# A mixture-of-experts block on eight cores: where the second expert's first weights stand in the transfer queue, which PSUM slot two blocks of transposed rows take, and when a unit's last values run

## The chip, the cores and the metric

The kernel runs on the 8 cores of one Trainium2 chip, one batch row of 2048 tokens on each core, with no traffic between the cores. The metric is the device time of one execution in microseconds (us), which is that of the slowest core. Three runs of the kernel before gave 1058.23, 1059.45 and 1062.76 us, so its median is 1059.45 us. All rows of the trace come from one further execution of 1057.41 us; its slowest core (core 6) spans 1055.8 us from its first to its last instruction, and 1.6 us lie outside that span.

## The reference

```python
xn = layernorm(x)                                   # [8, 2048, 1024], one batch row per core
out = x + attention(xn) + ffn(xn)                   # ffn itself adds xn once more

def attention(h):                                   # 8 heads of 128 + 32, low-rank q and kv of width 32
    c_q, c_kv = h @ W_DQ + b_DQ, h @ W_DKV + b_DKV
    q = concat(c_q @ W_UQ + b_UQ, c_q @ W_QR + b_QR)
    k = concat(c_kv @ W_UK + b_UK, h @ W_KR + b_KR)
    a = softmax(q @ k.T / sqrt(160))
    return (a @ (c_kv @ W_UV + b_UV)) @ W_O + b_O

def ffn(x):                                         # 8 experts, width 2048, 2 experts for each token
    gates = sinkhorn((x @ router_w.T + router_b) / max(temperature, 0.1), 3 iterations)
    w, idx = top_k(gates, 2);  w = w / (sum(w) + 1e-8)
    expert_e(x) = (relu(x @ wg[e]) * (x @ wp[e])) @ wo[e]
    return x + sum over the two experts of w * expert_idx(x)
```

## The kernel before, in words

**Stages.** A first stage (until about 125 us) normalises the rows, projects them to width 32, computes the gates and makes for each expert a list of its tokens: at most 544, held as four tiles of 128 rows and one of 32. It also writes `x` plus the feed-forward's own input to the output array `y` in HBM. Then the eight experts run one after the other, and the results are added to rows of `y`.

**One expert `e` on TensorE** (the loop at L872). Sixteen up groups `ft`, each 16 matmuls of 128x512 (`up`, L812: eight for the gate, eight for the product), then `down` for the five row tiles in the order `JORD = (0, 4, 1, 2, 3)`: four of 32 matmuls (L845), and the small tile 4, second in order, by `down_rest` (L860). `up_rest` (L822) after `ft` 7 and 15 treats the 32 rows beyond 512. Between the up groups stands attention: "unit" `u` (512 queries, 4 heads) is spread over the up groups of expert `u-1`, with two `scores` and the `values` of the key tile before in each group (L690, L692, L704). Unit 1 has only ten key tiles left in expert 0; units 2 to 7 have all sixteen in experts 1 to 6, so that `values(u, 15)` is left over after `ft` 15. Between the down tiles stand the transposes of the next expert's rows (`x_tile`, L802): `XAT = ((0, 1), (), (2, 3), (4,), ())` puts tiles 0 and 1 behind the first down tile.

**PSUM.** Slots 0 to 2 (two banks each) are handed out by `plan()` to every use in program order, the one whose last use is longest ago first; slot 3 holds a unit's sums. `freed()` names the semaphore that shows a use's slot free, and `take()` (L651) makes TensorE wait for it. A down tile's slot is free when VectorE has added it to its rows in `s_yg` (`add_expert`, L1229), and that needs the rows of `y` to be there.

**Transfers.** GpSimd issues, in its program's order, all weights (`load_w`, L415 for `wg` and `wp`, L425 for `wexp`: twelve chunks to an expert, converted on the way, 1 MB each as written), the gathers of an expert's rows (`gather_x`, L436), the gathers of the rows of `y` to add to (`gather_y`, L448) and the scatters back (`scatter_y`, L459). All of these are on one software queue (q0). SyncE issues on another queue: for experts 1, 3, 5 and 7 it loads four tiles of `y` when all of the last expert's scatters have landed (L358), VectorE adds the attention output to them (`add_projection`, L1244, behind up groups 5 and 6), and SyncE stores them (L362). Weights go to a ring of twelve buffers: chunks 0 to 3 of an expert are free to load when the `up_rest` of `ft` 7 of the expert before has run, 4 to 7 when that of `ft` 15 has, 8 to 11 when its last down tile has.

For expert 0 the rows of `y` can be gathered only late, since their buffer holds the attention's output weights until `out_weights` (after `ft` 11) has used them; for the other experts they are gathered earlier or between the up groups 1 to 5 or 10 to 14.

Of the kernel before, what the change touches and what calls it, by code (L numbers as in the profile page):

```python
# [21 lines left out]
E = 8  # L22
# [41 lines left out]
def gate_steps(n):  # L64
    out = []
    for it in range(3):
        for nm, o in GPOS.items():
            if it == 0 and nm == "A2":
                o = GPOS["A1"]
            if n == it * GLEN + o:  # L70
                out.append((nm, it))
    if n == A5POS:
        out.append(("A5", 0))
    if n == RKPOS:
        out.append(("RK", 0))
    if n == LSPOS:
        out.append(("LS", 0))
    return out
# [27 lines left out]
def key_tiles(e):  # L106

    if e not in UNIT_OF:
        return []
    return list(range(K1 if e == 0 else 0, 16))  # L110


def next_unit(e):

    return UNIT_OF.get(e + 1)


def projected(e, ft):

    if e % 2 == 0 or ft not in YFT:  # L120
        return []
    i = 4 * (e // 2) + 2 * YFT.index(ft)
    return [i, i + 1]


def plan():

    where, before, last, order = {}, {}, {}, [0, 1, 2, 3]

    def use(u, allowed):  # L130
        k = [x for x in order if x in allowed][0]
        order.remove(k)
        order.append(k)
        where[u], before[u], last[k] = k, last.get(k), u

    use(("Q", 0), (0, 1, 2))
    for n in range(16 + K1):
        if n % 16 == 0:
            use(("U", n // 16), (3,))
        for n2 in (2 * n, 2 * n + 1):  # L140
            use(("S", n2), (0, 1, 2))
            for nm, it in gate_steps(n2):
                if nm[0] == "P" or nm in ("RK", "LS"):
                    use((nm, it), (0, 1, 2))
        if n == LSPOS // 2:
            use(("Q", 1), (0, 1, 2))
    for j in range(5):
        use(("X", 0, j), (0, 1, 2))
    for e in range(E):
        u = UNIT_OF.get(e)  # L150
        kts = key_tiles(e)
        if u is not None and e >= 1:
            use(("U", u), (3,))
        for ft in range(16):

            g, p = ("G", e, ft), ("P", e, ft)
            use(p, (0, 1, 2))
            where[g], before[g] = where[p], before[p]
            if before[p] is not None and before[p][0] == "P":
                before[g] = ("G",) + before[p][1:]  # L160
            if ft < len(kts):
                for p in range(2):
                    use(("S", 32 * u + 2 * kts[ft] + p), (0, 1, 2))
            if ft % 8 == 7:
                use(("R", e, ft // 8), (0, 1, 2))
            if e == 0 and ft in WFT:
                use(("W", WFT.index(ft)), (0, 1, 2))
            for i in projected(e, ft):
                use(("Y", i), (0, 1, 2))
        for q in range(5):  # L170
            use(("O", e, q), (0, 1, 2))
            if q == 0:
                use(("H", e), (0, 1, 2))
            if q == 2 and next_unit(e) is not None:
                use(("Q", next_unit(e)), (0, 1, 2))
            if e + 1 < E:
                for j in XAT[q]:
                    use(("X", e + 1, j), (0, 1, 2, 3) if q >= 2 else (0, 1, 2))
    return where, before


# [38 lines left out]
def build_nc(T):  # L220
    NT = T // 128
    NB = T // 512
    WHERE, BEFORE = plan()

    nc = bass.Bass("TRN2", target_bir_lowering=False)
# [12 lines left out]
    with contextlib.ExitStack() as stack:  # L238
# [159 lines left out]
        def _(g):  # L398
# [29 lines left out]
            def gather_x(e, j):  # L428
                if j == 0 and e >= 1:
                    g.wait_ge(m["t_x"], 5 * e)  # L430
                    g.wait_ge(m["v_wl"], 2 * e)
                if j == 0 and e >= 2:
                    g.wait_ge(m["v_ea"], 5 * (e - 2) + 2)
                r = 128 if j < 4 else 32
                off = bass.IndirectOffsetOnAxis(ap=S["lst"][0:r, 5 * e + j:5 * e + j + 1], axis=0)
                g.indirect_dma_start(out=xsb[0:r, j, :].bitcast(I32), out_offset=None, in_=dxn, in_offset=off  # L436
                                     ).then_inc(m["xs"], 16)
# [66 lines left out]
            for e in range(E):  # L504
                xft, yft = (GFT[1], GFT[0]) if e in (2, 4, 6) else GFT
                if e == 0:

                    yft = (11, 12, 13, 14, 15)
                for ft in range(16):
                    if ft == 8 and e + 1 < E:  # L510
                        for i in range(4):
                            load_w(e + 1, i)
                    if e == 0 and ft == 11:
                        g.wait_ge(m["t_wp"], 3)
                        g.wait_ge(m["v_ls"], 3)
                    if ft in xft and e + 1 < E:
                        g.wait_ge(m["t_g"], 16 * e + ft)
                        gather_x(e + 1, xft.index(ft))
                    if ft in yft:
                        g.wait_ge(m["t_g"], 16 * e + ft)  # L520
                        gather_y(e, yft.index(ft))
                if e + 1 < E:
                    for i in range(4, 8):
                        load_w(e + 1, i)
                for q in range(5):
                    scatter_y(e, q)
                if e + 1 < E:
                    for i in range(8, NW):
                        load_w(e + 1, i)
# [3 lines left out]
            with g.If(bad > 0):  # L533
# [6 lines left out]
                for b in range(E * 4):  # L540
                    e = b // 4
# [27 lines left out]
        def _(t):  # L569
# [125 lines left out]
            def values(u, kt):  # L695
                n = 16 * u + kt
                t.wait_ge(m["s_ex"], 2 * n + 2)
                if kt == 0:
                    take(("U", u))
                    if u == 0:  # L700
                        t.wait_ge(m["v_tm"], 2 * NB)
                for b, w in ((6, S["ckt"][:, kt, :]), (7, S["onesb"][:, 0:32])):
                    for j in range(4):
                        mm = t.matmul(pb[32 * j:32 * j + 32, b * 512:(b + 1) * 512], w,  # L704
                                      S["Eb"][:, (2 * n + j // 2) % 4, (j % 2) * 512:(j % 2 + 1) * 512],
                                      start=(kt == 0), stop=(kt == 15))
                mm.then_inc(m["t_pv"], 1)
# [108 lines left out]
            def up_rest(e, hf):  # L816

                k = take(("R", e, hf))
                for c in range(8):
                    for g4 in range(4):  # L820
                        wt = ring[:, 4 * hf + 2 * (g4 // 2) + c // 4, :].rearrange("p (c f) -> p c f", c=4)
                        mm = t.matmul(pb[32 * g4:32 * g4 + 32, 2 * k * 512:(2 * k + 1) * 512], S["xT"][:, c, TC:CAP],  # L822
                                      wt[:, c % 4, (g4 % 2) * 512:(g4 % 2 + 1) * 512], start=(c == 0), stop=(c == 7))
                mm.then_inc(m["t_r"], 1)
# [47 lines left out]
            for e in range(E):  # L872
                u = UNIT_OF.get(e)
                kts = key_tiles(e)
                t.wait_ge(m["v_x"], 5 * (e + 1))
                for ft in range(16):
                    up(e, ft, 0, "G", "t_g")
                    up(e, ft, 1, "P", "t_p")
                    if ft < len(kts):
                        scores(u, kts[ft], 0)  # L880
                        scores(u, kts[ft], 1)
                    if 0 < ft <= len(kts):
                        values(u, kts[ft - 1])
                    if ft % 8 == 7:
                        up_rest(e, ft // 8)
                    if e == 0 and ft in WFT:
                        out_weights(WFT.index(ft))
                    for i in projected(e, ft):
                        out_proj(i)
                for q in range(5):  # L890
                    if JORD[q] == 4:
                        down_rest(e, q)
                    else:
                        down(e, q)
                    if q == 0 and len(kts) == 16:
                        values(u, 15)
                    if q == 2 and next_unit(e) is not None:
                        q_proj(next_unit(e))
                    if e + 1 < E:
                        for j in XAT[q]:  # L900
                            x_tile(e + 1, j)
                    elif q == 0:
                        range_flag()
# [725 lines left out]
```

## Time and profile before

| | |
|---|---|
| median of the three runs | 1059.45 us (1058.23 to 1062.76) |
| profiled execution | 1057.41 us |
| its spans, core by core | 1040.4 to 1055.8 us (core 6) |
| TensorE busy on core 6 | 987.3 us, 94% |
| VectorE, ScalarE, GpSimd busy | 33%, 36%, 21% |
| chain that ended last | TensorE 83%, DMA 8%, VectorE 4% |
| of it, the gather of `y` rows (`s_yg<-y,s_lst`) | 4% |
| software queue q0 | 76.2% of the 16 DMA engines' time |
| the queue of SyncE (q1) | 11.1% |

Busy shares say how much of the span an engine had an instruction in flight; the chain says which work, followed back from the last instruction, nothing else could have hidden. TensorE is near its whole span, and the DMA engines are near saturation in most of the 40 slices of the page, so a stage has to be looked at by itself to see which of the two it waits for. Names such as `s_ring` (the weight ring), `s_yg` (rows of `y`), `s_moe` (hidden values and the gathered rows) and `s_xT` (transposed rows) are the program's own.

### The profile page before, as it was taken

Reading aid. Unit: us, or ns where it says so; the run is one execution under the profiler, and the core shown is the slowest. Engines: PE = TensorE matmul, PEld = TensorE weight load, DVE = VectorE, ACT = ScalarE, POOL = GpSimd, SP = SyncE. Lnnn points to the kernel's source line nnn. Section 1 sums busy time; section 2 is a strip of 40 time slices with the busy share of each in tenths; the row PEclk is TensorE's granted clock in tenths of the full one; section 3 lists DMA queues with packets and bytes.
Section 4 is the critical chain, followed back from the end, with each engine's and each line's share of the span. In section 5 each row is a group of like instructions: output and inputs, shape, how many; then the busy total and the mean of one; then the engine's idle time right before and its main releaser. Section 6 shows DMA issues by size and latency. Waiting matters only on the chain.

```text
span 1055.8 us, 16843 instructions; the slowest of 8 cores (1040.4 to 1055.8 us)
## 1 busy us (share of the span) xinstructions
PE 987.3 (94%) x6283; PEld 408.9 (39%) x6283; DVE 348.8 (33%) x554; ACT 382.5 (36%) x472; POOL 219.5 (21%) x245
## 2 busy tenths in 40 slices
PE   6777799929999999999999999999999999999996
PEld 3432333414333443344333433344334433344442
DVE  5945412206131441135221611153312511162231
ACT  3767645100445125531444045512453055401110
POOL 4320511111311230212112131123021122111111
PEclk6999799969999999999999999999999999999999
DMA  9699599999799969967999979887998899698921
GB/s 261 207 230 240 120 155 161 182 188 196 170 225 190 165 156 209 168 105 177 185 230 194 184 143 189 165 131 171 217 199 185 166 167 188 125 195 173 217 68 64
DMA packets 79159, 186.38 MB, mean 177 GB/s; under 512 B 7615, under 2 KB 7871, under 8 KB 79039
## 3 DMA queue, kind: packets, MB, share of 16 engines
q0 software_dynamic: 65056, 146.72, 76.2%
q1 hardware_dynamic: 11952, 38.44, 11.1%
q8 instruction: 55, 0.90, 0.3%
q10 hardware_dynamic: 2064, 0.07, 0.1%
q14 instruction: 32, 0.26, 0.1%
HBM read 250.44 MB, written 38.86 MB: 274 GB/s over the span
## 4 chain that ended last, share of the span: by engine, by line
PE 83%; DMA 8%; DVE 4%; issue 2%; ACT 1%; POOL 0%; SPq 0%; DVEq 0%; POOLq 0%; ACTq 0%
PE psum L812 42%; PE psum L845 21%; PE psum L690 6%; PE psum L704 5%; DMA s_yg<-y,s_lst 4%; PE psum L822 3%; PE psum L802 2%; DMA s_ring<-x 2%; PE psum L860 2%; PE psum L714 1%; DMA xn_rows<-s_wr 1%; DVE s_bst L1022 1%; DVE s_yg L1229 1%; DMA y<-s_ring 1%; PE psum L721 0%
## 5 line engine op out<-in xcount | busy, mean ns | idle before, releaser
L812 PE MATMUL psum<-s_xT,s_ring 128*128 128x512 bf16 x2048 | 463.1, 380 | 0.8 <-DVE s_xT L1312 0.8
L1492 ACT ACTIVATE s_Eb<-psum 128x1024 bf16<-128x1024 f32 x256 | 248.2, 1023 | 157.5 <-PE psum L692 156.1
L812 PEld LDWEIGHTS psum<-s_xT,s_ring 128*128 128x128 bf16 x2048 | 192.0, 98 | 261.8 <-issue 46.0
L1358 DVE TENSOR_TENSOR s_moe<-s_rl,psum 128x512 bf16<-128x512 bf16 x128 | 88.1, 688 | 439.6 <-PE psum L812 434.7
L845 PE MATMUL psum<-s_ring,s_moe 128*128 128x512 bf16 x1024 | 227.4, 379 | 0.0
L1538 ACT ACTIVATE s_rl<-psum 128x512 bf16<-128x512 f32 x128 | 76.4, 597 | 329.7 <-PE psum L812 329.6
L845 PEld LDWEIGHTS psum<-s_ring,s_moe 128*128 128x128 bf16 x1024 | 97.5, 98 | 120.0 <-issue 7.2
L690 PE MATMUL psum<-s_qt,s_P 64*128 64x512 bf16 x256 | 81.7, 394 | 2.0 <-DVE s_qt L1200 1.8
L692 PE MATMUL psum<-s_qt,s_kk 64*128 64x512 bf16 x256 | 81.9, 394 | 0.0
L1229 DVE SCALAR_TENSOR_TENSOR s_yg<-psum,s_wl,s_yg 128x1024 f32<-128x1024 f32 x32 | 41.0, 1282 | 113.2 <-PE psum L845 91.6
L459 POOL DMA_INDIRECT y<-s_yg,s_lsts x32 | 31.6, 989 | 214.1 <-DVE s_yg L1229 177.5
L415 POOL DMA_DIRECT2D s_ring<-wg x32 | 25.5, 804 | 222.0 <-PE psum L822 219.7
L436 POOL DMA_INDIRECT s_moe<-xn_rows,s_lst x40 | 38.5, 962 | 116.8 <-PE psum L812 102.8
L448 POOL DMA_INDIRECT s_yg<-y,s_lst x32 | 30.7, 961 | 141.2 <-PE psum L812 80.4
L704 PE MATMUL psum<-s_Eb,s_ckt 128*32 128x512 bf16 x512 | 52.4, 399 | 4.9 <-ACT s_Eb L1492 4.1
L704 PE MATMUL psum<-s_Eb,s_cb 128*32 128x512 bf16 x512 | 51.2, 389 | 0.0
L802 PE MATMUL psum<-s_cb,s_moe 128*128 128x128 bf16 (+1 forms) x320 | 26.7, 233 | 23.8 <-DVE s_yg L1229 22.4
L1552 ACT ACTIVATE s_moe<-psum 64x1024 f32<-64x1024 f32 x8 | 8.2, 1021 | 105.9 <-PE psum L860 105.9
L690 PEld LDWEIGHTS psum<-s_qt,s_P 64*128 64x128 bf16 x256 | 15.2, 94 | 60.7 <-issue 60.5
L572 PE MATMUL psum<-s_un 128*128 128x512 bf16 x113 | 35.2, 446 | 2.2 <-POOL s_un L399 1.8
L802 PEld LDWEIGHTS psum<-s_cb,s_moe 128*128 128x128 bf16 (+1 forms) x320 | 23.4, 152 | 33.7 <-issue 33.3
L704 PEld LDWEIGHTS psum<-s_Eb,s_ckt 128*32 128x32 bf16 x512 | 13.4, 93 | 59.2 <-issue 59.0
(187 smaller groups left out, 590.2 us busy)
## 6 DMA issues: line engine op xcount, KB each, us to landing
s_ring<-wg POOLq DMA_DIRECT2D x32, 1024.0 KB, 19.2
s_ring<-wp POOLq DMA_DIRECT2D x32, 1024.0 KB, 27.8
s_ring<-wexp POOLq DMA_DIRECT2D x32, 1024.0 KB, 26.1
s_ring<-x SPq DMA_DIRECT2D x16, 512.0 KB, 12.7
y<-s_ring SPq DMA_DIRECT2D x16, 512.0 KB, 18.2
s_yg<-y SPq DMA_DIRECT2D x16, 512.0 KB, 14.6
y<-s_yg SPq DMA_DIRECT2D x16, 512.0 KB, 9.0
xn_rows<-s_moe SPq DMA_DIRECT2D x16, 256.0 KB, 19.1
```

The costliest lines, as they stand in the source:

```text
L436: g.indirect_dma_start(out=xsb[0:r, j, :].bitcast(I32), out_offset=None, in_=dxn, in_offset=off).then_inc(m["xs"], 16)
L572: t.matmul(bank(b), warm[:, 0:128], warm[:, 128:640], start=True, stop=True)
L690: t.matmul(bank(2 * k), S["P96"][0:64, kt * 128:(kt + 1) * 128], S["qt"][0:64, u % 2, p, :], start=True, stop=True)
L692: t.matmul(bank(2 * k + 1), S["kk2"][64:128, kt * 128:(kt + 1) * 128], S["qt"][64:128, u % 2, p, :], start=True, stop=True).then_inc(m["t_ ...
L704: mm = t.matmul(pb[32 * j:32 * j + 32, b * 512:(b + 1) * 512], w, S["Eb"][:, (2 * n + j // 2) % 4, (j % 2) * 512:(j % 2 + 1) * 512], start ...
L802: mm = t.transpose(bankb(2 * k)[:, c * 128:c * 128 + r], xsb[0:r, j, c:D:8], S["eyeb"][0:r, 0:r])
L812: mm = t.matmul(bank(2 * k + i), wt[:, c % 4, (ft % 8) * 128:(ft % 8 + 1) * 128], S["xT"][:, c, 0:TC], start=(c == 0), stop=(c == 7))
L845: mm = t.matmul(pb[:, (2 * k + dh) * 512:(2 * k + dh + 1) * 512], hT[:, f, j * 128:(j + 1) * 128], wt[:, f % 4, dh * 512:(dh + 1) * 512], ...
L1229: v.scalar_tensor_tensor(yg[j], ps, S["wl"][:, e % 2, j:j + 1], yg[j], ALU.mult, ALU.add).then_inc(m["v_ea"], 1)
L1358: v.tensor_tensor(hT[:, ft, 0:TC], S["rl"][:, n % 2, :], bank(2 * k + 1), ALU.mult).then_inc(m["v_h"], 1)
L1492: s.activation(out=S["Eb"][:, n2 % 4, :], in_=slot(WHERE[("S", n2)]), func=AF.Exp, scale=SC).then_inc(m["s_ex"], 1)
L1538: s.activation(out=S["rl"][:, n % 2, :], in_=bank(2 * k), func=AF.Relu).then_inc(m["s_relu"], 1)
```

## The change

Three edits. (1) GpSimd issues the second expert's chunks 0 to 3 behind the five gathers of the first expert's `y` rows instead of at `ft` 8; for the other experts nothing is moved. (2) In `plan()` a tile of transposed rows no longer takes the slot of the down tile just before it. (3) `values(u, 15)` stands behind the `up_rest` of `ft` 15 instead of behind the first down tile. The slot numbers of most later uses change with (2).

```diff
@@ plan() @@
-                    use(("X", e + 1, j), (0, 1, 2, 3) if q >= 2 else (0, 1, 2))
+                    use(("X", e + 1, j), [k for k in ((0, 1, 2, 3) if q >= 2 else (0, 1, 2)) if k != where[("O", e, q)]])
@@ gpsimd @@
-                    if ft == 8 and e + 1 < E:
+                    if ft == 8 and 1 <= e < E - 1:
                         for i in range(4):
                             load_w(e + 1, i)
...
                 if e + 1 < E:
-                    for i in range(4, 8):
+                    for i in range(0 if e == 0 else 4, 8):
                         load_w(e + 1, i)
@@ tensor @@
                     if ft % 8 == 7:
                         up_rest(e, ft // 8)
+                    if ft == 15 and len(kts) == 16:
+                        values(u, 15)
...
                         down(e, q)
-                    if q == 0 and len(kts) == 16:
-                        values(u, 15)
```

GpSimd's order in expert 0, before: L436 are the gathers of expert 1's rows, L415 its chunks 0 to 3 and then 4 to 7, L448 the gathers of expert 0's `y` rows, L459 its scatters.

```order
L436 DMA s_moe<-xn_rows,s_lst 32x520
L415 DMA s_ring<-wg 128x4x1024 x2
L415 DMA s_ring<-wp 128x4x1024 x2
L448 DMA s_yg<-y,s_lst 128x1024
L448 DMA s_moe<-y,s_lst 32x1024
L448 DMA s_yg<-y,s_lst 128x1024 x3
L415 DMA s_ring<-wg 128x4x1024 x2
L415 DMA s_ring<-wp 128x4x1024 x2
L459 DMA y<-s_yg,s_lsts 2048x1024
```

And the same place after, where each line number is larger by one:

```order
L437 DMA s_moe<-xn_rows,s_lst 32x520
L449 DMA s_yg<-y,s_lst 128x1024
L449 DMA s_moe<-y,s_lst 32x1024
L449 DMA s_yg<-y,s_lst 128x1024 x3
L416 DMA s_ring<-wg 128x4x1024 x2
L416 DMA s_ring<-wp 128x4x1024 x2
L416 DMA s_ring<-wg 128x4x1024 x2
L416 DMA s_ring<-wp 128x4x1024 x2
L460 DMA y<-s_yg,s_lsts 2048x1024
```

Four loads have moved from ahead of the five gathers to behind them, so that all eight loads of expert 1's up weights stand in one row.

TensorE between the first and the second down tile of expert 1, before: L845 is the first down tile's last matmul pair, L704 `values(2, 15)`, L802 the transposes of tiles 0 and 1, L860 the second down tile.

```order
L845 MATMUL psum<-s_ring,s_moe 128x512
L704 MATMUL psum<-s_Eb,s_ckt 32x512 [waits sem_s_ex]
L704 MATMUL psum<-s_Eb,s_ckt 32x512 x3
L704 MATMUL psum<-s_Eb,s_cb 32x512 x4
L802 MATMUL psum<-s_cb,s_moe 128x128 [waits sem_v_rr,sem_xs]
L802 MATMUL psum<-s_cb,s_moe 128x128 x7
L802 MATMUL psum<-s_cb,s_moe 128x128 [waits sem_v_ea]
L802 MATMUL psum<-s_cb,s_moe 128x128 x7
L860 MATMUL psum<-s_ring,s_moe 32x512 [waits sem_v_hr]
```

And after, with line numbers larger by two:

```order
L847 MATMUL psum<-s_ring,s_moe 128x512
L804 MATMUL psum<-s_cb,s_moe 128x128 [waits sem_v_rr,sem_xs]
L804 MATMUL psum<-s_cb,s_moe 128x128 x7
L804 MATMUL psum<-s_cb,s_moe 128x128 [waits sem_v_hr]
L804 MATMUL psum<-s_cb,s_moe 128x128 x7
L862 MATMUL psum<-s_ring,s_moe 32x512 [waits sem_v_ea,sem_v_hr]
```

The wait for VectorE's addition (`v_ea`) has moved from the second block of transposes to the second down tile, and the eight value matmuls are gone from here. In expert 0 the same place reads the same but for L704, which it never had.

## Rows read from the trace of the kernel before

**Rows 1.** Span and mean granted TensorE clock, core by core.
```profile
core 0: 1055.3 us, clock 0.975
...
core 5: 1052.1 us, clock 0.977
core 6: 1055.8 us, clock 0.969
```

**Rows 2.** Timeline, core 6: start us, us, engine, line, operation [idle before <- releaser].
```profile
195.59 1.02 POOL L448 DMA_INDIRECT s_yg<-y,s_lst  x1 [18.81 <-PE psum L736]
...
217.48 0.66 PE L802 MATMUL psum<-s_cb,s_moe 128*128 128x128 bf16 x8
236.22 1.28 DVE L1229 SCALAR_TENSOR_TENSOR s_yg<-psum,s_wl,s_yg 128x1024 f32<-128x1024 f32 x1 [21.50 <-DMA s_yg<-y,s_lst]
...
237.65 1.05 PE L802 MATMUL psum<-s_cb,s_moe 128*128 128x128 bf16 x8 [19.52 <-DVE s_yg L1229]
...
238.63 3.60 PE L860 MATMUL psum<-s_ring,s_moe 128*32 128x512 bf16 x32
...
265.43 3.62 PE L812 MATMUL psum<-s_xT,s_ring 128*128 128x512 bf16 x16
```

**Rows 3.** TensorE's waits, 200 to 250 us: total, times, longest; cores 0 and 5.
```profile
PE psum L802 <- DVE s_yg L1229: 16.6, 1, 16.6
...
PE psum L802 <- DVE s_yg L1229: 13.5, 1, 13.5
```

**Rows 4.** Windows, core 6: stretch, its us, busy per engine, PEclk, DMA share, GB/s.
```profile
222.00:242.00 20.00, 4.35 (x40) 1.92 (x40) 3.88 (x7) 0.00 (x0) 0.00 (x0) 0.50 1.04 205
255.00:275.00 20.00, 20.00 (x106) 8.61 (x105) 7.29 (x9) 4.56 (x6) 7.07 (x8) 1.00 0.57 145
264.00:269.00 5.00, 5.00 (x26) 2.10 (x26) 1.28 (x1) 0.60 (x1) 1.03 (x2) 1.00 0.10 42
```

**Rows 5.** The same view of core 0.
```profile
255.00:275.00 20.00, 20.00 (x107) 8.56 (x105) 6.52 (x9) 5.08 (x6) 7.07 (x8) 1.00 0.61 154
264.00:269.00 5.00, 5.00 (x26) 2.01 (x25) 1.91 (x2) 0.91 (x2) 1.82 (x3) 1.00 0.19 74
```

**Rows 6.** Landing, core 6: wp issued 176.0, y 204.2, wp 213.3 us.
```profile
DMA to landing us min/median/max: 58.1/58.1/58.1
...
DMA to landing us min/median/max: 38.0/38.0/38.0
...
DMA to landing us min/median/max: 50.8/50.8/50.8
```

**Rows 7.** Timeline, core 6, expert 1's first down tile's end.
```profile
355.45 1.28 DVE L1229 SCALAR_TENSOR_TENSOR s_yg<-psum,s_wl,s_yg 128x1024 f32<-128x1024 f32 x1 [3.17 <-PE psum L845]
355.68 0.71 PE L802 MATMUL psum<-s_cb,s_moe 128*128 128x128 bf16 x8
...
356.88 0.69 PE L802 MATMUL psum<-s_cb,s_moe 128*128 128x128 bf16 x8 [0.49 <-DVE s_yg L1229]
...
357.50 1.91 PE L860 MATMUL psum<-s_ring,s_moe 128*32 128x512 bf16 x32
```

**Rows 8.** Landing, core 6, expert 1: wp issued 311.9, fourth y 330.2 us.
```profile
DMA to landing us min/median/max: 33.7/33.7/33.7
...
DMA to landing us min/median/max: 19.5/19.5/19.5
```

**Rows 9.** Core 0, expert 1: first y issued 315.7 us, its landing.
```profile
DMA to landing us min/median/max: 31.2/31.2/31.2
```

**Rows 10.** Timeline, core 0, VectorE: expert 1's first addition.
```profile
354.66 1.28 DVE L1229 SCALAR_TENSOR_TENSOR s_yg<-psum,s_wl,s_yg 128x1024 f32<-128x1024 f32 x1 [3.17 <-PE psum L845]
```

**Rows 11.** Landing, core 6: SyncE's fourth load of y, issued 273.3 us.
```profile
DMA to landing us min/median/max: 19.9/19.9/19.9
```

**Rows 12.** Timeline, core 6: third and fourth attention addition, next scores.
```profile
301.46 2.51 DVE L1244 TENSOR_TENSOR s_yg<-s_yg,psum 128x1024 f32<-128x1024 f32 x2 [1.71 <-PE psum L721]
...
306.13 0.39 PE L690 MATMUL psum<-s_qt,s_P 64*128 64x512 bf16 x1
```

## The prediction

> **What bounds the kernel now.** I read the spans of the cores first: the time is that of the slowest core, so a change is worth what it takes from core 6, and only until the next one is slowest [rows 1]. Core 0 is 0.5 us behind core 6 and core 5 3.7 us. I then asked for TensorE's waits, since the chain that ended last is 83% TensorE. One of them is long: in the transposes of expert 1's tile 1 TensorE stands 19.52 us on core 6, 16.6 on core 0, 13.5 on core 5 [rows 2, 3]. The releaser is VectorE's addition at 236.22, which itself waited 21.50 us for the gathered rows of `y` [rows 2]. The third view is the landing of transfers, to see why rows asked for at 195.59 are so late. The last of the four weight chunks issued ahead of them, at 176.0, takes 58.1 us and lands at 234.1; the addition starts 2 us later; the fifth gather, issued at 204.2, lands at 242.2 [rows 2, 6]. So the queue serves them in the order of issue, and the rows stand behind 4 MB that nobody needs before 265.43, where expert 1 begins [rows 2]. The DMA share from 222 to 242 is 1.04, so no transfer was idle meanwhile, and the granted clock there is 0.50, the lower of the two levels, 1.2 GHz [rows 4].
>
> **Edit 1: the loads behind the gathers.** The gathers now go first. Chunks 4 to 7 took 21.9 us (242.2 to 213.3 + 50.8 = 264.1) and the five gathers about 8 (234.1 to 242.2) [rows 6]. At the same pace chunks 0 to 3 began at about 212, so what stood ahead of them in the queue was done by then. The rows take their place there: the first fifth lands near 214, before TensorE starts the transposes at 217.48 [rows 2]. So the rows cost TensorE nothing; the price if the pace was lower is a microsecond or two.
>
> What then comes late next: the second down tile still waits for the addition itself. At expert 1, with rows in time, TensorE goes on 1.43 us after the addition starts (355.45 to 356.88) [rows 7]; with 0.3 us from the last matmul to the addition, the second down tile of expert 0 starts at 217.48 + 0.3 + 1.43 = 219.2 instead of 238.63, so 19.4 us earlier. It also ran at the low clock: 3.60 us against 1.91 at expert 1 [rows 2, 7], another 1.7. Together 21.1 us on core 6, that is the wait plus 1.6; core 0 gets 18.2 and core 5 15.1 the same way [rows 3]. Their spans would be 1034.7, 1037.1 and 1037.0; the other cores end lower by the same working. Expert 1 would begin at 265.43 - 21.1 = 244.3 on core 6.
>
> **What the moved loads cost.** The same bytes pass in another order, so chunk 3 lands when the last gather did, 242.2 [rows 6]. Its first use is some 2.7 us into the first up group, three quarters of its 3.62 us [rows 2]: 247.0. That is 4.8 us of margin, so nothing is paid. Ends: nothing below, and above that the order is not kept (third rival). Behind the loads on GpSimd stand chunks 4 to 7 and the scatters; chunks 4 to 7 end at 264.1 as before and are used from `ft` 8 on, eight groups after 244.3.
>
> **What is given back.** TensorE is 21 us earlier, the queue is not. Before, the DMA engines had slack between 255 and 275: share 0.57 on core 6, so (1.04 - 0.57) x 20 = 9.4 us, and 0.61 on core 0, 8.8 us by the same sum [rows 4, 5]. With expert 1's work asked for earlier this slack is used up, and all that follows lands earlier by it, but not by 21. Two places need it.
>
> First, expert 1's own `y` rows. On core 0 they land at 315.7 + 31.2 = 346.9 and the addition that needs them begins at 354.66, so there were 7.8 us in hand [rows 9, 10]. It will want them at 354.66 - 18.2 = 336.5. They land at 346.9 - 8.8 = 338.1 if all engines fill their slack, which is 1.6 us late.
>
> How much of the slack a landing gets back has two ends. A load ends with its slowest DMA engine; between 264 and 269 the share is 0.10 on core 6 and 0.19 on core 0, so in these 5 us nearly every engine stood still [rows 4, 5]. The slack that surely belongs to the slowest engine too is (1.04 - 0.10) x 5 = 4.7 us and (1.04 - 0.19) x 5 = 4.3 us. The rows then land on core 0 at 342.6, 6.1 us late. The Trainium skill ("DMA: Bandwidth & Descriptors", section Latency and other measured facts) says that two of the sixteen engines are usually slower than the rest in traces, most likely only for GpSimd's transfers; by that rule the smaller slack is the right one throughout, and core 0 would end at 1043.2. The share agrees so far, falling to 0.10 rather than at once from full to none (0.57 is the mean of the twenty us) [rows 4]; no view here shows which engines end last. I take the middle, 3.8 us on core 0.
>
> On core 6 the last chunk ahead of those rows lands at 311.9 + 33.7 = 345.6 and the fourth gather at 330.2 + 19.5 = 349.7, so I put the first near 347.5 [rows 8]. Needed at 355.45 - 21.1 = 334.4, landing at 338.1 to 342.8: 3.7 to 8.4 us late, middle 6. Ends of the spans: core 0 1037.1 + 1.6 to 6.1, core 6 1034.7 + 3.7 to 8.4, both near 1038.5 to 1043.2, middle 1041. Should the clock fall again in so short a wait, up to 1.7 us come on top.
>
> Second, SyncE's loads of `y` for the attention output. They wait for all scatters of expert 0, which stand in the queue behind chunk 7. The fourth lands at 273.3 + 19.9 = 293.2 and is added from 302.7; wanted at 281.6 on core 6 [rows 11, 12]. By the same 9.4 or 4.7 us it lands at 283.8 to 288.5, so 2.2 to 6.9 us late. TensorE needs the slot from 306.13 on, and the addition ends at 304.0 [rows 12], so 2 us are covered and 0.2 to 4.9 are paid. This is not added to the first: what TensorE loses here it does not lose at the `y` rows, which are wanted later by as much.
>
> **Edits 2 and 3.** In experts 1 to 6 the wait before the second block of transposes is 0.49 us [rows 7]. The addition was covered by eight value matmuls and one transpose block; now it is covered by two transpose blocks of 0.7 us, and the wait stands in front of the second down tile. About the same work covers it, so I take 0. Ends: a block of transposes that moves into the wait, 0.62 us (356.88 to 357.50) six times, 3.7 us gained; a second wait like the first where the values now run sooner after their exponentials, 0.49 us six times, 2.9 us lost. In expert 0 there are no such values; the block that now runs during the wait is already in the 219.2.
>
> **Sum.** Slowest span 1055.8 to 1041, so the profiled execution would go from 1057.41 to 1042.6, that is 14.8 us less. It stood 2.0 us below the median of the runs, so I take the same 14.8 from 1059.45: 1044.6.
>
> **Rivals.** (a) The whole gain: the slack is used fully and HBM serves the denser stretch faster. For it: core 0 is late by only 1.6 us at that end. Against: the rows 4 and 5 show little slack beyond that. Slowest span 1037.1, time 1059.45 - 18.7 = 1040.8.
>
> (b) The queue gives back most: the transfers slow as all cores lose their pauses together, and every landing in expert 1 is about 5 us later than my late end. Core 6 pays 8.4 + 5 + 1.7 of clock, ending at 1049.8: 1053.4. For it: DMA share at 1.04 [rows 4]; against: the bytes are the same and the shares were as full on both cores before.
>
> (c) Expert 1's first weights come too late. If the eight chunks, now issued in a row, are served together instead of in turn, chunk 3 lands with chunk 7, at 264.1; and if the queue runs dry while GpSimd waits for `ft` 15, up to 204.2 - 195.59 = 8.6 us later. TensorE then waits at the start of expert 1 until 264 to 273 and pays 1.7 of clock: 0.4 to 9 us later than 265.43. It is slower from a landing at about 266.5 on; mid to late that is 1059.45 + 6 = 1065. Against it: 58.1 and 50.8 us for chunks issued 37 us apart mean landings 30 us apart, in turn [rows 6].
>
> (d) The change does not do what it says: the gathers are late for another reason than the four chunks, say the scattered reads. No change, 1059. Against it: all five landed within 8 us of the last chunk [rows 2, 6].
>
> **How the numbers follow.** My forecast has 0.50, (a) 0.27, (b) 0.12, (c) 0.06, (d) 0.05. The likeliest's own range is 1040.8 to 1049. From (a), with 3.7 from the other edits at most, to the late end of (b) it is 1037 to 1055, leaving (c) and (d) out. What a measurement of this kernel can tell from no change is about 0.5%, 5.3 us. Faster than 1054.2: forecast, (a) and most of (b), 0.88; same: (d) and a little of (b) and (c), 0.07; slower: most of (c), 0.05.
>
> **What would show it.** Right: no wait of over 2 us at the second block of transposes or the second down tile of expert 0; clock 1.00 through 205 to 245; expert 1 beginning near 244 on core 6; a new wait of 2 to 6 us at expert 1's second down tile, released by VectorE and behind it a gather, or at its attention additions. Wrong: TensorE waiting for `s_ring` at expert 1's first up group (c); VectorE still waiting over 5 us for expert 0's rows (d); no new wait at all (a). Waits of over 1 us at the values after the last up group, or a gap at the second down tile of experts 2 to 6 above 0.5 us, would show edits 2 and 3 mis-sized.

## The result, and the profile after

The changed kernel takes 1058.12 us (median of 16 runs) against 1060.36 us of the kernel before in the same series (16 runs). The ratio is 0.9972, with a 95% interval of 0.9959 to 0.9986: 2 to 3 us less, or 0.3%, where 14.8 us less were forecast. 1058.12 lies above the upper end of the range, 1055. The fall is real, but smaller than the 0.5% that were set as the bound: the change is worth next to nothing.

The first view is again the span and granted clock of each core, now of the changed kernel [rows 1].

```profile
core 0: 1048.2 us, clock 0.976
...
core 3: 1052.6 us, clock 0.971
core 4: 1056.0 us, clock 0.973
core 5: 1049.3 us, clock 0.970
core 6: 1056.7 us, clock 0.972
```

In these two executions core 0 has gained 7.1 us and core 5 2.8 us. But cores 3 and 4, which were the fastest before (1040.4 and 1043.0), have lost 12 and 13 us, and core 6 has not moved. The timeline of core 6 after the change shows both halves [rows 2, 7]; line numbers are larger by one on GpSimd and SyncE and by two on the others. L449 are the gathers of expert 0's `y` rows, L416 expert 1's chunks, L460 the scatters, L359 SyncE's loads of `y`, L1246 the attention additions.

```profile
199.77 0.95 POOL L449 DMA_INDIRECT s_yg<-y,s_lst  x1 [39.28 <-PE psum L738]
...
208.36 0.94 POOL L449 DMA_INDIRECT s_yg<-y,s_lst  x1 [2.00 <-PE psum L814]
209.30 1.62 POOL L416 DMA_DIRECT2D s_ring<-wg  x2
...
214.54 3.63 PE L847 MATMUL psum<-s_ring,s_moe 128*128 128x512 bf16 x16
...
223.63 1.91 PE L862 MATMUL psum<-s_ring,s_moe 128*32 128x512 bf16 x32 [0.82 <-DVE s_yg L1231]
...
248.74 3.62 PE L814 MATMUL psum<-s_xT,s_ring 128*128 128x512 bf16 x16
251.27 0.97 POOL L460 DMA_INDIRECT y<-s_yg,s_lsts  x1 [6.61 <-DVE s_yg L1231]
...
282.98 2.07 SPq L359 DMA_DIRECT2D s_yg<-y  x4
...
292.62 1.22 DVE L1246 TENSOR_TENSOR s_yg<-s_yg,psum 128x1024 f32<-128x1024 f32 x1 [16.80 <-DMA s_yg<-y]
293.98 0.58 PE L692 MATMUL psum<-s_qt,s_P 64*128 64x512 bf16 x1 [11.72 <-DVE s_yg L1246]
```

The same places before the change, the start of expert 0's first down tile and SyncE's loads:

```profile
210.34 3.63 PE L845 MATMUL psum<-s_ring,s_moe 128*128 128x512 bf16 x16
...
271.37 2.42 SPq L358 DMA_DIRECT2D s_yg<-y  x4
```

The 19.52 us of [rows 2] are gone: TensorE waits 0.82 us for the addition, and the second down tile runs at the high clock, 1.91 us. But in expert 1's scores TensorE stands 11.72 us, until 45 us after expert 1 began. It waits for VectorE's attention addition, that waits 16.80 us for SyncE's load of `y`, and that load is issued only at 282.98, 34.2 us after expert 1 began; before it was issued at 271.37, 5.9 us after [rows 2]. SyncE waits there for the last scatter, issued at 251.27. The chain that ended last has the same piece (start, us, what):

```profile
251.27 31.64 DMA y<-s_yg,s_lsts
284.51 21.67 DMA s_yg<-y
```

TensorE's waits say what that costs (total, times, longest), on core 6 and on core 4:

```profile
PE psum L692 <- DVE s_yg L1246: 15.8, 3, 11.7
...
PE psum L862 <- DVE s_yg L1231: 5.7, 7, 0.8
```

```profile
PE psum L692 <- DVE s_yg L1246: 17.5, 2, 14.8
```

The other cores have 8.2, 14.7, 10.2, 14.7, 9.7 and 8.9 us of it (cores 0, 1, 2, 3, 5, 7). The eight sum to 99.7 us; the eight waits that went sum to 106.0 us (16.6, 13.7, 15.2, 7.0, 8.3, 13.5, 19.5, 12.2) [rows 2, 3]. What was gained at expert 0 is paid again, almost whole, at expert 1.

Why the scatters land so late is in the windows of core 6, after the change (the last two columns are DMA share and GB/s) [rows 4].

```profile
195.00:200.00 5.00, 5.00 (x24) 1.86 (x23) 1.64 (x3) 0.00 (x0) 0.23 (x1) 1.00 0.49 164
200.00:205.00 5.00, 5.00 (x25) 2.25 (x23) 1.10 (x2) 0.80 (x2) 2.53 (x3) 1.00 0.60 162
205.00:210.00 5.00, 5.00 (x24) 2.25 (x23) 1.27 (x2) 0.99 (x2) 2.58 (x3) 1.00 0.57 191
210.00:215.00 5.00, 5.00 (x48) 2.07 (x47) 0.79 (x2) 0.88 (x2) 2.41 (x4) 1.00 0.70 143
215.00:235.00 20.00, 19.17 (x137) 9.69 (x136) 10.86 (x14) 1.33 (x2) 5.00 (x7) 1.00 1.07 154
235.00:255.00 20.00, 20.00 (x101) 8.93 (x99) 9.91 (x11) 2.66 (x4) 5.63 (x7) 1.00 1.06 153
255.00:275.00 20.00, 20.00 (x121) 7.39 (x121) 2.75 (x4) 10.61 (x13) 5.15 (x6) 1.00 1.05 203
```

And the same stretches before the change:

```profile
195.00:215.00 20.00, 20.00 (x120) 9.02 (x119) 5.05 (x8) 2.98 (x5) 7.80 (x9) 1.00 1.05 170
215.00:235.00 20.00, 3.13 (x21) 1.64 (x18) 0.00 (x0) 0.00 (x0) 0.00 (x0) 0.67 1.05 203
235.00:255.00 20.00, 17.35 (x109) 8.04 (x110) 13.15 (x15) 1.02 (x1) 2.95 (x3) 0.82 1.07 185
```

From 195 to 215 the share has fallen from 1.05 to 0.59 (the mean of the first four rows), so (1.05 - 0.59) x 20 = 9.2 us of the queue are lost, most of it before the first chunk is issued at 209.30. After that it is full without a break, and the slack of 255 to 275 is used up (1.05 against 0.57) [rows 4].

From 215 to 255 fewer bytes pass, 154 and 153 GB/s where there were 203 and 185. In part that is another kind of transfer, and not a slower queue. In the trace's packet records a packet of the weight chunks is 2048 bytes and one of the rows of `y` 4096. The software queue q0 of core 6 (packets, MB, share of the 16 engines' time):

| stretch | before | after |
|---|---|---|
| 195 to 215 | 1562, 3.37, 104.4% | 1021, 3.28, 58.5% |
| 215 to 235 | 1617, 4.05, 105.4% | 1534, 3.05, 106.7% |
| 235 to 255 | 1744, 3.67, 105.9% | 1532, 3.04, 106.1% |

Most of the gathers have moved from the second stretch to the first. So the first moves nearly the same bytes in a third fewer packets, and the second loses a quarter of its bytes but only 5% of its packets. In the third the packets are 12% fewer. There a packet takes longer: share x 16 x 20 us, divided by the packets, is 0.209 and 0.194 us before and 0.223 and 0.222 after, in the second and the third stretch.

Core 6 is not typical. The next table has every core. "Lost" is the queue time lost ahead of the chunks, against a share of 1.05, in steps of 5 us from 25 us before expert 0's first down tile to 5 us after its start. "Load" is SyncE's first load of `y`, in us after that start. "Passed" counts the packets of the weight chunks 8 to 11 that had been moved by then, though these chunks are issued behind the last scatter, for which the load waits. "Wait" is TensorE's wait at the attention additions.

| core | lost | load, before | load, after | passed, before | passed, after | wait, after |
|---|---|---|---|---|---|---|
| 0 | 3.5 | 58.1 | 61.2 | 0 | 367 | 8.2 |
| 1 | 2.4 | 55.5 | 68.8 | 3 | 605 | 14.7 |
| 2 | 5.6 | 57.5 | 62.9 | 4 | 579 | 10.2 |
| 3 | 6.4 | 48.5 | 69.2 | 1 | 832 | 14.7 |
| 4 | 5.8 | 50.1 | 71.4 | 1 | 723 | 17.5 |
| 5 | 10.2 | 55.3 | 62.9 | 1 | 368 | 9.7 |
| 6 | 9.3 | 61.0 | 68.4 | 0 | 728 | 15.8 |
| 7 | 9.9 | 54.0 | 62.4 | 5 | 508 | 8.9 |
| mean | 6.6 | 55.0 | 65.9 | 2 | 589 | 12.5 |

The wait follows the time of the load closely. It does not follow the lost queue time: core 1 lost least, 2.4 us, and waits 14.7, core 7 lost 9.9 and waits 8.9. It goes rather with the packets that passed the scatters. At 0.22 us and 16 engines, 589 packets are 8 us of the queue's time (an estimate), which it gave to weights while the last scatter had not landed. So two things stand beside the long row of chunks, a queue that had too little to do and a queue that is not served strictly in the order of issue, and no run below takes the second away by itself.

### The profile page after: what moved, and what is told of

The parts are those of the page before. It is cut to its first block, busy times and chain, and to the rows that moved or that the text cites. A ratio compares the mean times of both kernels' runs of the same rounds, so it can differ in the third digit from the quotient of the medians.

```text
span 1056.7 us, 16843 instructions; the slowest of 8 cores (1043.3 to 1056.7 us)
## 1 busy us (share of the span) xinstructions
PE 987.4 (93%) x6283; PEld 410.7 (39%) x6283; DVE 348.1 (33%) x554; ACT 382.7 (36%) x472; POOL 220.0 (21%) x245
## 4 chain that ended last, share of the span: by engine, by line
PE 82%; DMA 9%; DVE 3%; ACT 2%; issue 2%; another core or an unknown queue 0%; SPq 0%; POOL 0%; DVEq 0%; ACTq 0%; POOLq 0%
PE psum L814 40%; PE psum L847 21%; PE psum L706 6%; PE psum L692 5%; DMA y<-s_ring 3%; DMA y<-s_yg,s_lsts 3%; PE psum L824 3%; DMA s_yg<-y 2%; PE psum L804 1%; PE psum L862 1%; ACT s_Eb L1494 1%; DVE s_yg L1231 1%; PE psum L716 1%; DMA s_ring<-x 1%; PE psum L574 1%
## 5 line engine op out<-in xcount | busy, mean ns | idle before, releaser
L692 PE MATMUL psum<-s_qt,s_P 64*128 64x512 bf16 x256 | 82.1, 392 | 20.7 <-DVE s_yg L1246 15.8
L460 POOL DMA_INDIRECT y<-s_yg,s_lsts x32 | 31.7, 991 | 191.5 <-DVE s_yg L1231 177.4
L416 POOL DMA_DIRECT2D s_ring<-wg x32 | 25.5, 803 | 219.5 <-PE psum L824 217.2
L449 POOL DMA_INDIRECT s_yg<-y,s_lst x32 | 30.7, 960 | 161.7 <-PE psum L814 117.0
L437 POOL DMA_INDIRECT s_moe<-xn_rows,s_lst x40 | 38.9, 973 | 117.1 <-PE psum L814 106.7
L1554 ACT ACTIVATE s_moe<-psum 64x1024 f32<-64x1024 f32 x8 | 8.2, 1021 | 87.0 <-PE psum L862 87.0
L1246 DVE TENSOR_TENSOR s_yg<-s_yg,psum 128x1024 f32<-128x1024 f32 x16 | 19.5, 1221 | 34.5 <-DMA s_yg<-y 22.7
L824 PE MATMUL psum<-s_ring,s_xT 128*32 128x512 bf16 x512 | 30.6, 380 | 0.0
```

The lines of the kernel that those rows point to most:

```text
L692: t.matmul(bank(2 * k), S["P96"][0:64, kt * 128:(kt + 1) * 128], S["qt"][0:64, u % 2, p, :], start=True, stop=True)
```

## The experiments

The theory (Q in the expectations): GpSimd issues nothing while it waits for `out_weights`, which frees the gathers' buffers, and for the up groups between which the last gathers stand, and expert 1's chunks now stand behind that wait. So the queue runs dry, and then all eight chunks stand ahead of the scatters, SyncE's loads and the additions. The rivals are that edits 2 and 3 make the new wait, and that the place ahead of the scatters costs as much however well the queue is fed.

For each kernel the table gives the stages, read from where the first up, down and `down_rest` rows of experts 0 and 1 start in TensorE's timeline, as means over the 8 cores in us. "to tile 2" is from expert 0's first down tile to its second, "expert 1" from its first up group to its second down tile, "rest" from there to the end.

| kernel | up groups of expert 0 | to tile 2 | to expert 1 | expert 1 | rest | span |
|---|---|---|---|---|---|---|
| before | 76.0 | 22.0 | 26.9 | 92.1 | 698.4 | 1049.1 |
| changed | 75.8 | 9.1 | 25.1 | 107.1 | 698.4 | 1050.3 |
| e1, edit 1 alone | 75.6 | 9.6 | 25.1 | 104.6 | 698.4 | 1047.1 |
| e2, edits 2 and 3 alone | 75.6 | 21.6 | 27.0 | 92.0 | 698.3 | 1047.9 |
| e3, two chunks ahead | 75.6 | 9.2 | 25.1 | 98.5 | 698.0 | 1040.2 |
| e4, scatters ahead | 75.9 | 9.1 | 25.1 | 114.5 | 700.1 | 1058.3 |
| e5, one chunk ahead | 75.6 | 9.1 | 25.1 | 99.1 | 699.1 | 1042.6 |
| e6, three chunks ahead | 75.8 | 13.8 | 27.2 | 92.0 | 698.1 | 1040.5 |
| e7, e3 and later additions | 76.0 | 9.5 | 25.3 | 97.4 | 699.9 | 1041.2 |
| e8, fewer bytes | 75.8 | 9.1 | 25.1 | 92.0 | 698.0 | 1034.0 |

What is missing to the span lies ahead of expert 0's first up group: 133.1 to 134.8 us. In the profiled execution of the changed kernel it is 138.9 on core 6 and 136.8 on core 4, against 133.2 on core 6 before; no edit touches that stretch, and e1, with the same GpSimd edit, has a mean of 133.8. So some 1 us of the mean span after is not the change's.

### Edit 1 alone (e1)

```diff
-                    if ft == 8 and e + 1 < E:
+                    if ft == 8 and 1 <= e < E - 1:
...
-                    for i in range(4, 8):
+                    for i in range(0 if e == 0 else 4, 8):
```

> Edit 1 alone (the second expert's chunks 0 to 3 behind the gathers; slots and values as in the kernel before). Theory Q: from the end of expert 0 to the end of expert 1 the DMA queue is the bound, and a wait taken from TensorE at one place comes back at the next; here the 13 to 20 us at expert 0's transposes go and TensorE waits 8 to 18 us at expert 1's attention additions, time 0.995 to 1.000 of before, the same as the changed kernel. Theory S: the new wait comes from the other slots or from the earlier values; then it is absent here and the time is about 0.985.

Measured: 1055.13 us against 1056.12, ratio 0.9985 (0.9969 to 1.0001). The old wait is gone and the new one stands on all eight cores (3.9 to 13.1 us); on core 6, where L690 and L1244 are the lines of before:

```profile
PE psum L690 <- DVE s_yg L1244: 10.1, 2, 7.1
```

So edit 1 makes both, the gain and the loss.

### Edits 2 and 3 alone (e2)

```diff
-                    use(("X", e + 1, j), (0, 1, 2, 3) if q >= 2 else (0, 1, 2))
+                    use(("X", e + 1, j), [k for k in ((0, 1, 2, 3) if q >= 2 else (0, 1, 2)) if k != where[("O", e, q)]])
...
+                    if ft == 15 and len(kts) == 16:
+                        values(u, 15)
...
-                    if q == 0 and len(kts) == 16:
-                        values(u, 15)
```

> Edits 2 and 3 alone (loads as in the kernel before). Theory Q: the wait of 7 to 20 us for expert 0's rows of y stands unchanged, now at the second down tile, no wait at expert 1's attention additions, time 0.997 to 1.003. Theory S: waits of 8 to 18 us at expert 1's attention additions appear here too, on top of the old one, time about 1.01.

Measured: 1055.04 us, ratio 0.9987 (0.9975 to 0.9999). The old wait has moved one instruction down, from the second block of transposes to the second down tile, and there is none at the attention additions; core 6:

```profile
PE psum L860 <- DVE s_yg L1229: 18.3, 7, 13.5
```

The stages of all experts are those of before but for 0.4 us. Beside edit 1 the two edits are worth half a microsecond at tile 2 (9.6 in e1, 9.1 in the changed kernel). At expert 1 the changed kernel takes 2.5 us more than e1 (107.1 against 104.6), but the cores of each differ by more (103.0 to 111.7 and 99.0 to 107.8, one execution each) and the intervals of the two ratios overlap, so no cost of the two edits there is shown.

### Two chunks ahead, two behind (e3)

The difference to the changed kernel:

```diff
-                    if ft == 8 and 1 <= e < E - 1:
-                        for i in range(4):
+                    if ft == 8 and e < E - 1:
+                        for i in range(2 if e == 0 else 4):
...
-                    for i in range(0 if e == 0 else 4, 8):
+                    for i in range(2 if e == 0 else 4, 8):
```

> The changed kernel with chunks 0 and 1 of the second expert issued at up group 8 as before and only chunks 2 and 3 behind the gathers. Theory Q: the stretch in which the queue ran dry in the changed kernel (195 to 215 us on core 6, DMA share 0.5 to 0.7, about 9 us lost) is filled; the rows of y still land in time or up to 4 us late; the wait at expert 1's attention additions falls from 6 to 15 us to 0 to 7; time 5 to 9 us under the changed kernel, about 0.990 of before. Theory O: what hurts is only that the scatters stand behind eight chunks; then that wait stays at 6 to 15 us and the time is that of the changed kernel, 0.997.

Measured: 1049.70 us, ratio 0.9921 (0.9894 to 0.9948). The dry stretch is full, and the `y` rows are still in time; core 6:

```profile
195.00:215.00 20.00, 19.39 (x126) 9.29 (x126) 4.08 (x6) 2.38 (x4) 6.47 (x8) 1.00 1.06 219
```

```profile
PE psum L862 <- DVE s_yg L1231: 6.0, 7, 1.1
...
PE psum L692 <- DVE s_yg L1246: 3.4, 2, 2.7
```

The wait at the attention additions falls from 15.8 to 3.4 us here, to 1.0 to 6.5 us over the cores. All eight chunks still stand ahead of the scatters; two of them are only issued earlier (at 169.57 instead of 209.30 on core 6). That gives back 8.6 of the 15.0 us that expert 1 had lost on the mean, so theory O, by which the place alone counts, falls. It does not show how much of that is the idle time by itself, and 607 to 810 packets of chunks 8 to 11 still pass the scatters here.

### Scatters ahead of the last four chunks (e4)

```diff
-                    for i in range(0 if e == 0 else 4, 8):
+                    for i in range(0, 4) if e == 0 else range(4, 8):
...
-                    for i in range(8, NW):
+                    for i in range(4 if e == 0 else 8, NW):
```

> The changed kernel with the second expert's chunks 4 to 7 issued behind the first expert's scatters instead of ahead of them. Both theories: SyncE's loads of y start some 6 us after expert 1 begins instead of 34, and the wait at its attention additions is gone (under 1 us). Theory Q: the queue's total work is the same, so TensorE waits 8 to 18 us later on, at chunks 4 to 7 (up group 8 of expert 1) or at expert 1's own rows of y (its second down tile); time 0.993 to 1.003. Theory O: no such wait, slowest span about 1040, time about 0.984.

Measured: 1065.52 us, ratio 1.0074 (1.0053 to 1.0096), slower than expected. SyncE's loads are issued at 252.86 and no addition waits, but two others do; TensorE on core 6:

```profile
300.71 1.86 PE L814 MATMUL psum<-s_xT,s_ring 128*128 128x512 bf16 x4 [8.00 <-DMA s_ring<-wp]
...
363.05 3.60 PE L862 MATMUL psum<-s_ring,s_moe 128*32 128x512 bf16 x32 [15.19 <-DVE s_yg L1231]
```

The weights of `ft` 8 come 8.0 us late and expert 1's own `y` rows 15.2 us, because the weights now stand behind scatters that wait for VectorE: the queue is half empty meanwhile (share 0.48 from 235 to 255 on core 6, 1.06 in the changed kernel). This order moves the idle queue to another place, and somebody else waits.

### One and three chunks ahead (e5, e6)

```diff
+                        for i in range(1 if e == 0 else 4):      # e5, with range(1 if e == 0 else 4, 8) below
+                        for i in range(3 if e == 0 else 4):      # e6, with range(3 if e == 0 else 4, 8) below
```

> The changed kernel with one chunk (0) of the second expert ahead of the gathers. Theory Q (the queue bounds from the end of expert 0 to the end of expert 1; the changed kernel loses the time in which the queue runs dry): about half of that stretch is filled, the wait at expert 1's attention additions lies between the changed kernel's (13 us mean over what the stage needs) and two ahead's (6 us), near 9; time about 0.994 of before. Theory O (only the eight chunks ahead of the scatters matter): as the changed kernel, 0.997.

> The changed kernel with three chunks (0 to 2) ahead of the gathers. Theory Q: the queue never runs dry, so nothing more is filled than with two; the rows of y land some 7 us later than with two ahead and TensorE waits 2 to 9 us at expert 0's second down tile, and less by as much at expert 1's additions; time as two ahead or a little over, 0.991 to 0.995. Theory O: time between the changed kernel and the kernel before, 0.997 to 1.000.

Measured: e5 1047.38 us, ratio 0.9906 (0.9888 to 0.9923), better than expected; e6 1046.43 us, 0.9902 (0.9882 to 0.9923). One chunk leaves the queue partly dry (0.94 and 0.81 from 195 to 205 on core 6) and additions wait up to 10.0 us, or on four cores (1, 2, 4 and 6) expert 1's second down tile 4.0 to 5.4 us. With three, core 6:

```profile
223.10 3.60 PE L862 MATMUL psum<-s_ring,s_moe 128*32 128x512 bf16 x32 [5.95 <-DVE s_yg L1231]
...
262.99 2.38 SPq L359 DMA_DIRECT2D s_yg<-y  x4
```

The old wait is back in part, at the low clock's 3.60 us (4.1 to 7.0 us of wait over the cores), and then nothing waits: the stage of expert 1 is 92.0 us on every core. The loads of `y` are issued 54.1 us after expert 0's first down tile (262.99 - 208.88) instead of 68.4 (282.98 - 214.54); on the mean of the cores 55.1 instead of 65.9, which is where they stood before the change (55.0). The intervals of one, two and three chunks overlap, so the runs do not rank them; all three beat both kernels, and e6 has the lowest median of those that compute everything (its cores end at 1036.9 to 1044.9 us).

### Later additions (e7)

To e3 this adds, for expert 1's additions alone, up groups 7 and 8 instead of 5 and 6:

```diff
+    yft = (7, 8) if e == 1 else YFT
```

> Two chunks ahead, and expert 1's attention additions behind up groups 7 and 8 instead of 5 and 6. Both theories: no wait over 1 us at those additions, since they are wanted 10 us later. Theory Q: the queue hands over expert 1's own rows of y no earlier than with two ahead (some 94 to 96 us after expert 1 begins, wanted 92 after), so of the 6 us mean that stood at the additions 3 to 5 us come back at expert 1's second down tile; time 1 to 3 us under two ahead, about 0.990. Theory O: all 6 us are gained, about 0.986.

Measured: 1049.02 us, ratio 0.9926 (0.9911 to 0.9940), the same as e3. The additions no longer wait, but the second down tile of expert 1 does, on seven cores, as on core 0:

```profile
PE psum L863 <- DVE s_yg L1232: 14.7, 7, 9.8
```

So a wait avoided at the first place is met at the second: expert 1's stage takes 97.4 us on the mean against 98.5 in e3.

### A quarter of expert 1's chunks 4 to 7 (e8)

```diff
-                    g.dma_start(out=dst.rearrange("p (c f) -> p c f", c=4),
-                                in_=src.rearrange("(p c) f -> p c f", c=8)[:, 4 * ch:4 * ch + 4, :])...
+                    n = 1 if e == 1 and i >= 4 else 4
+                    g.dma_start(out=dst.rearrange("p (c f) -> p c f", c=4)[:, 0:n, :],
+                                in_=src.rearrange("(p c) f -> p c f", c=8)[:, 4 * ch:4 * ch + n, :])...
```

> The changed kernel with a quarter of the bytes of expert 1's chunks 4 to 7 (three quarters of these weights are left out, so expert 1 computes with leftover weights). Theory Q: some 22 us less in the queue ahead of the scatters; no wait at expert 1's attention additions nor at its rows of y, expert 1 from its start to its second down tile 92 us on every core, spans 1031 to 1040, time 0.983 to 0.987: what the changed kernel would give if the queue were not the bound, and what the forecast took for TensorE's side (spans of 1035 to 1037). Theory S (the slots or the values cost TensorE time): waits of 8 us and more remain at the additions, 0.997.

Measured: 1037.04 us, ratio 0.9802 (0.9783 to 0.9822). Three quarters of the weights of expert 1's chunks 4 to 7 are left out. With these 3 MB taken off the queue all the rest of the changed kernel's order stays, and both waits are gone on all eight cores; core 6, whose seven waits at the second down tile are the additions themselves:

```profile
PE psum L863 <- DVE s_yg L1232: 5.6, 7, 0.8
```

The time is a little below what was expected (0.983 to 0.987), the spans are 1031.5 to 1036.2 us. The queue still runs short of work ahead of the chunks here (5.8 to 11.7 us lost over the cores, counted as in the table above), so that alone makes no wait; it takes the full 8 MB of chunks as well. This is what the change would be worth if the transfers could follow: the 1034.7 to 1037.1 that the prediction had before it gave time back to the queue.

## Why the prediction was wrong

**Right: the wait and what it is worth to TensorE.** The rows did stand behind the four chunks, and with the chunks moved the second down tile starts 9.1 us after the first (214.54 to 223.63); the prediction's 219.2 is 8.9 us after the first tile's start in the trace of before. The 1.7 us of clock came too (3.60 to 1.91). Over the cores the two stages fell by 12.9 and 1.8 us, and e8 shows that the whole sum stood to be had.

**Right: edits 2 and 3 at nothing.** The six waits of experts 1 to 6 went from 2.9 us in all to 4.8 on core 6, at their new place, with one block of transposes more as cover, and the rest of the kernel takes 698.4 us in both. e2 puts the two edits at 0.1 to 2.6 us less for the whole kernel.

**Wrong: "so what stood ahead of them in the queue was done by then", the start of the chunks.** The prediction put the start of chunks 0 to 3 at 212 by the pace of chunks 4 to 7, 21.9 us for four [rows 6]. The trace of before had their own landings:

```profile
DMA to landing us min/median/max: 39.0/39.0/39.0
...
DMA to landing us min/median/max: 45.7/45.7/45.7
...
DMA to landing us min/median/max: 51.1/51.1/51.1
```

Issued at 173.70, 174.50 and 175.27, they land at 212.7, 220.2 and 226.3, and the fourth at 234.1 [rows 6]. One that lands at 212.7 and stands 7 us ahead of the next has not begun at 212. They are 7.1 us apart, so the first began near 205.6 (an estimate, one step back), and by then the work ahead of it was done. In the changed kernel the last of the five gathers lands at 208.36 + 6.7 = 215.1, half a microsecond after the first down tile starts (214.54); the prediction had the first of them near 214, 3.7 us after that start (210.34). Five gathers that GpSimd issues over some 9 us did not fill the queue by themselves (share 0.49 to 0.70 on core 6), and whatever was issued behind them came too late for that. The prediction did have a dry queue, of up to 8.6 us, but only in rival (c), where it asked what that does to expert 1's first weights. These had margin (no `s_ring` wait stands at expert 1's start). It was not asked of the forecast itself.

**Wrong, and the term that made the time: "What is given back".** The sum took 4.7 to 9.4 us of slack at 255 to 275 as won for what follows [rows 4]. The stretch did fill, in part with weights that passed the scatters. But 9.2 us of queue time were lost at 195 to 215 on core 6 (2.4 to 10.2 over the cores). And the fourth to sixth chunk landed 8.1 us apart, where chunks 4 to 7 had come 5.5 us apart before; the second and third came 7.1 us apart, as the first four had before. The landings are these (core 6, after; the second, third and sixth chunk, issued at 210.09, 210.86 and 215.90):

```profile
DMA to landing us min/median/max: 21.2/21.2/21.2
...
DMA to landing us min/median/max: 27.5/27.5/27.5
...
DMA to landing us min/median/max: 46.8/46.8/46.8
```

They land at 231.3, 238.4 and 262.7. The prediction wanted SyncE's loads issued 4.7 to 9.4 us earlier than before; counted from expert 0's first down tile, 61.0 us before (271.37 - 210.34), they came at 68.4, so 7.4 us later; over the cores 10.9 us later on the mean (65.9 against 55.0). With the queue kept fed (e6) it is 54.1 us on core 6, inside what was predicted, but on the mean of the cores 55.1, so even then nothing is given back. How the delay divides between the idle queue, slower packets and the packets that passed the scatters stays open. The term "0.2 to 4.9 are paid" at the attention additions was therefore 15.8 us on core 6 and 8.2 to 17.5 over the cores, in the place that the prediction named second and did not add. Expert 1's own `y` rows, named first, paid nothing on six cores, because the additions had already waited longer; on cores 0 and 5 the second down tile waited 3.4 and 1.7 us, against 0.8 on the others, which is the addition itself. e7 shows that debt once the additions are out of the way.

**The rivals.** (b), the queue gives back most, came nearest, by its price (1053.4). Its ground, transfers that slow as every core loses its pauses, was not tested; packets did take longer after 215 us (0.22 us against 0.19 to 0.21). (c) had the true premise and the wrong victim. (a) and (d) fall: e8 is (a) with fewer bytes, and the first wait went. By the rule on two slow DMA engines (the Trainium skill, "DMA: Bandwidth & Descriptors", section Latency and other measured facts) core 0 would have ended at 1043.2; it ended at 1048.2, and no run here shows which engines ended last, so the measured spans decide. That later weights passed the scatters fits engines that are not equally far, but no record names the engine of a packet.

**The slowest core.** The time was summed along core 6 with cores 0 and 5 behind it, and "the other cores end lower" was taken as safe. Their old waits were 7.0 and 8.3 us on cores 3 and 4, their new ones 14.7 and 17.5. Nor is it one core's part to be slowest: in 28 executions of the kernel before that ran beside the experiments (1053.67 to 1058.86 us), each of the eight cores was the slowest at least once, core 6 only once, and its span went from 1037.1 to 1055.8 us. So the sum for a time that is a maximum has to be made for all cores.

## What to carry to other kernels

When loads move behind something that itself has to wait, look at what the queue does in between: find when the work ahead of the old place ended, from the landings of the moved transfers themselves, and ask what the queue does until the new place. The time of what is wanted next, here SyncE's load, has to be followed on every core: the queue time lost did not say which core would wait. Slack seen downstream is worth only as much as the new order leaves of it. And splitting a move can be better than making it: one to three of the four chunks left at the old place kept the queue busy, and the rows in time or nearly so, for 0.8 to 1.0% instead of 0.3%.

## What the runs showed of the hardware

A full DMA share does not mean one rate in GB/s. With the engines of every core at 1.05 to 1.08, the cores moved 203 to 227 GB/s each from 215 to 235 us before the change, and 143 to 165 GB/s in the same stretch after it, on the same queue. On core 6 the packets were nearly as many, 1617 and 1534, but the gathered rows of `y` move in packets of 4096 bytes and the converted weight chunks in packets of 2048. At a full share a packet took 0.19 to 0.22 us in the two stretches of 20 us from 215 to 255, before and after. What makes that differ was not tried and stays open.

The software queue is not served strictly in the order of issue. In the changed kernel 367 to 832 packets of weights (0.75 to 1.7 MB) that were issued behind the last scatter were moved on each core before SyncE's first load could be issued, which waits for that scatter to land; before the change, when the weights were issued only 2.4 to 2.9 us ahead of that load, it was 0 to 5. Whether the scatters landed later for it was not tried. So it stays open how much of the 15.0 us that expert 1 lost belongs to the packets' time, how much to the dry stretch and how much to this.
